# The keys' bias moved out of the key rows and into the maxima, in the second cross-attention of a Perceiver

## What was changed

The bias is left out of the keys. `key_part` goes, and one plain copy of 512 columns takes the place of its two activations. A tile of the bias by head is made in the first layer; behind the last group of the first pass TensorE multiplies the queries by it, ScalarE copies that 16x128 product to `m_t`, TensorE adds it to the turned maxima, and VectorE takes it off again in the shift that the second pass uses.

```diff
@@ -591,26 +594,18 @@
-            def key_part(slot, at):
-
-                for b in range(2):
-                    bs = slice(b * GK, (b + 1) * GK)
-                    last = act.activation(ke[slot][:, at + b * GK:at + (b + 1) * GK], ps[:, 6, bs], ACT.Identity,
-                                          bias=wx1[:, XQ1["bk"] + b:XQ1["bk"] + b + 1])
-                return last
-
             def keep_keys(g, slot, first):
...
-                key_part(slot, 0).then_inc(sem("keys1"), 1)
+                act.copy(ke[slot][:, 0:512], ps[:, 6, :]).then_inc(sem("keys1"), 1)
 
             def keep_rests(g, slot):
 
                 act.wait_ge(sem("k_rest"), g + 1)
-                key_part(slot, 512).then_inc(sem("k_lo"), 1)
+                act.copy(ke[slot][:, 512:1024], ps[:, 6, :]).then_inc(sem("k_lo"), 1)
@@ -672,6 +667,8 @@
             def pass2_1():
 
+                act.wait_ge(sem("q_psum"), 4)
+                act.copy(m_t[:], ps[0:HEADS[1], 1, 0:P]).then_inc(sem("q_kept"), 1)
                 act.wait_ge(sem("q_in"), 12 * 16)
@@ -938,8 +935,17 @@
                 keep_warm((4, 8)[layer], (5, 3)[layer])
+                if layer == 1:
+                    for b in range(DK):
+                        last = mm(ps[0:heads, 1, 0:P], bk_heads[:, b * 16:(b + 1) * 16], qt[:, b * P:(b + 1) * P], b, DK)
+                    last.then_inc(sem("q_psum"), 1)
                 pe.wait_ge(sem("max_q"), layer + 1)
-                pe.transpose(ps[0:heads, 4, 0:P], sm[:, 0:heads], ident).then_inc(sem("max_psum"), 1)
+                if layer == 0:
+                    pe.transpose(ps[0:heads, 4, 0:P], sm[:, 0:heads], ident).then_inc(sem("max_psum"), 1)
+                else:
+                    mm(ps[0:heads, 4, 0:P], sm[:, 0:heads], ident, 0, 2)
+                    pe.wait_ge(sem("q_kept"), 3)
+                    mm(ps[0:heads, 4, 0:P], ident[0:heads, 0:heads], m_t[:], 1, 2).then_inc(sem("max_psum"), 1)
@@ -1518,6 +1524,9 @@
+                link(dve.tensor_tensor(bk_heads.rearrange("p (b h) -> p b h", b=DK),
+                                       cst[:, CONST["heads1"]:CONST["heads1"] + 32].rearrange("p (b h) -> p b h", b=DK),
+                                       spread(wx1[:, XQ1["bk"]:XQ1["bk"] + DK], 16), ALU.mult))
@@ -1579,7 +1588,8 @@
-                    dve.tensor_scalar(m_n[:], ps[0:heads, 4, 0:P], -1.0, None, ALU.mult).then_inc(sem("max_t"), 1)
+                    dve.scalar_tensor_tensor(m_n[:], ps[0:heads, 4, 0:P], -1.0, m_t[:], ALU.mult, ALU.add)\
+                       .then_inc(sem("max_t"), 1)
```

More of the change, by code:

```diff
@@ L82 @@
 CONST["side"] = 458 + TOPK
-CONSTW = 458 + TOPK + 2
+CONST["heads1"] = 460 + TOPK
+CONSTW = 492 + TOPK
 LA = {"wq": 0, "wk": 512, "wv": 1024, "wo": 1536}
@@ L163, in perceiver @@
         ident = cst[:, 0:128]
+        bk_heads = sm[:, 224:256]
         def pieces(*parts):
@@ L1942, in constants @@
             np.broadcast_to(np.arange(TOPK, dtype=f)[None, :], (P, TOPK)),
-            np.where((p[:, None] % 32 // 16 == np.arange(2)[None, :]) & (p[:, None] < 96), f(1), f(0)))
+            np.where((p[:, None] % 32 // 16 == np.arange(2)[None, :]) & (p[:, None] < 96), f(1), f(0)),
+            (key_order().reshape(DK, P).T[:, :, None] // 16 == np.arange(16)[None, None, :]).reshape(P, 32).astype(f))
 def owners():
```

## The program it belongs to

```python
q = (query @ Wq + bq).reshape(B, Nq, NUM_HEADS, HEAD_DIM).transpose(0, 2, 1, 3)
k = (key @ Wk + bk).reshape(B, Nk, NUM_HEADS, HEAD_DIM).transpose(0, 2, 1, 3)
v = (value @ Wv + bv).reshape(B, Nk, NUM_HEADS, HEAD_DIM).transpose(0, 2, 1, 3)
attn = jnp.einsum('bhqd,bhkd->bhqk', q, k) * SCALE
attn = jax.nn.softmax(attn, axis=-1)
out = jnp.einsum('bhqk,bhkd->bhqd', attn, v)
```

## Baseline

| | |
|---|---|
| median of 3 runs | 1108.72 us (1107.97 to 1112.41) |
| profiled execution, its span | 1113.25 us, 1111.3 us |
| PE, ACT, DVE, POOL busy, whole span | 97%, 61%, 57%, 17% |
| 680 to 740 us: PE, DVE, ACT, POOL busy | 56.91, 55.73, 55.93, 42.35 us of 60 |
| the same stretch: DMA share, rate, granted clock | 0.74, 243 GB/s, 1.00 |
| chain of waits, 700 to 725 us, by line | ACT L598 32.0%, issue 15.5%, ACT L566 14.8%, PE L830 11.8% |

### Profiler output for the unedited kernel

The page is one execution under the profiler, slowest core; times in us unless marked ns, Lnnn a source line. Parts: engine busy times, 40 slices in busy tenths (PEclk is TensorE's granted clock), DMA queues, the critical chain, the costliest instruction groups (busy, mean ns, idle before and its releaser), DMA issues.

```text
span 1111.3 us, 29310 instructions
## 1 busy us (share of the span) xinstructions
PE 1073.9 (97%) x10316; PEld 881.9 (79%) x10316; DVE 635.2 (57%) x1068; ACT 680.0 (61%) x1198; POOL 189.3 (17%) x269
## 2 busy tenths in 40 slices
PE   9999999999999999999989999999989998999998
PEld 7887788888888888888875777777768887888873
DVE  6999544444444444444354789999984434444342
ACT  6987334343343434334331899999988897999631
POOL 0000100000000000000104667676720000000120
PEclk9999999999999999999999999999989999999998
DMA  5443700011001000100174677777768999999390
GB/s 184 141 140 117 319 30 28 28 38 28 28 28 28 28 28 30 36 28 19 66 297 150 223 253 249 241 245 244 247 207 213 231 216 202 246 241 243 93 401 6
DMA packets 73834, 161.78 MB, mean 146 GB/s; under 512 B 7697, under 2 KB 9169, under 8 KB 71633
## 3 DMA queue, kind: packets, MB, share of 16 engines
q1 hardware_dynamic: 64928, 119.06, 37.2%
q0 software_dynamic: 8880, 42.36, 10.3%
HBM read 122.57 MB, written 38.80 MB: 145 GB/s over the span
## 4 chain that ended last, share of the span: by engine, by line
PE 70%; ACT 9%; issue 8%; DVE 5%; DMA 5%; ACTq 1%; DVEq 1%; POOL 1%; SPq 0%; POOLq 0%
PE ps L773 41%; PE ps L978 8%; PE ps L1044 6%; ACT q_hk L598 6%; ACT wide L566 3%; DMA q_hk<-k_mem 3%; PE ps L830 2%; PE ps L755 1%; DMA q_le<-k_mem 1%; DVE wide L1550 1%; DVE wide L1558 1%; PE ps L834 1%; PE ps L831 1%; PE ps L833 1%; PE ps L832 1%
## 5 line engine op out<-in xcount | busy, mean ns | idle before, releaser
L1620 DVE TENSOR_TENSOR wide<-wide,probs 128x1024 f32<-128x1024 f32 x97 | 118.8, 1225 | 226.3 <-ACT probs L581 225.9
L1550 DVE TENSOR_TENSOR wide<-ps,wide 128x512 f32<-128x512 f32 (+1 forms) x194 | 184.4, 951 | 0.8 <-PE ps L773 0.8
L566 ACT CAST wide<-ps 128x512 bf16<-128x512 f32 x294 | 165.0, 609 | 11.6 <-PE ps L773 10.7
L581 ACT ACTIVATE probs<-ps 128x512 f32<-128x512 f32 x196 | 114.8, 599 | 78.8 <-PE ps L773 78.8
L773 PE MATMUL ps<-q_ha,t_ha 128*128 128x512 f32 x392 | 155.1, 396 | 1.1 <-ACT t_ha L556 1.1
L591 ACT ACTIVATE probs<-ps 128x1024 f32<-128x1024 f32 x132 | 128.3, 1025 | 26.1 <-PE ps L773 24.0
L1558 DVE TENSOR_TENSOR wide<-wide 128x512 bf16<-128x512 bf16 (+1 forms) x194 | 122.3, 630 | 19.5 <-ACT wide L566 18.9
L598 ACT ACTIVATE q_hk<-ps,wx 128x256 fp32r<-128x256 f32 x196 | 83.9, 489 | 24.8 <-PE ps L834 21.4
L576 ACT COPY weights_q<-ps 128x512 f32<-128x512 f32 x48 | 28.2, 588 | 106.2 <-PE ps L978 90.0
L773 PEld LDWEIGHTS ps<-q_ha,t_ha 128*128 128x128 f32 x392 | 74.3, 190 | 18.4 <-issue 1.5
L576 ACT COPY v_sb<-ps 128x512 f32<-128x512 f32 x50 | 29.4, 588 | 83.5 <-PE ps L773 83.5
(11 more groups left out here) (418 smaller groups left out, 2294.4 us busy)
## 6 DMA issues: line engine op xcount, KB each, us to landing
raw<-ctx_in SPq DMA_DIRECT2D x147, 256.0 KB, 2.7
k_mem<-q_hk SPq DMA_DIRECT2D x49, 512.0 KB, 3.0
v_mem<-probs SPq DMA_DIRECT2D x49, 256.0 KB, 3.4
wide<-v_mem SPq DMA_DIRECT2D x49, 256.0 KB, 5.4
q_le<-k_mem SPq DMA_DIRECT2D x34, 256.0 KB, 4.4
q_ab<-k_mem SPq DMA_DIRECT2D x32, 256.0 KB, 4.7
q_hk<-k_mem SPq DMA_DIRECT2D x32, 256.0 KB, 5.3
ring<-ex_in POOLq DMA_DIRECT2D x5, 1088.0 KB, 13.1
```

Of the source, the lines that this page charges most:

```text
L566: act.copy(half16[:, c:c + 512], ps[:, back_bank(layer, q) + u, :]).then_inc(sem(f"half{layer}"), 1)
L581: act.activation(e_keep[GT * slot + j][:, u * 512:(u + 1) * 512], ps[:, s_bank[j][u], :], ACT.Exp).then_inc(sem("exp0"), 1)
L1550: dve.tensor_tensor(r, scores, r, ALU.max).then_inc(sem(f"front{layer}"), 1)
L1620: dve.tensor_tensor(run[:, 0:1024], run[:, 0:1024], e, ALU.add).then_inc(sem("lsum"), 1)
```

## Measured

Faster: a run takes 1.6% less time than it did.

The changed kernel takes 1090.66 us (1089.54 to 1097.69, 4 runs) against 1108.35 us (1107.8 to 1112.41, 4 runs): ratio 0.9837, 95% interval 0.9807 to 0.9868, 17.7 us less.

The account below looks back on a forecast made before the run. The prediction took the ScalarE-TensorE loop through PSUM bank 6 as the limit, then VectorE. A gain of 0.27 us times 48, 13 us, less 1 to 2 us at the turn, net 11 us, gave 1098 us (1092 to 1105).

Parts of the forecast that it names:

- The loop: Second layer's first pass, ScalarE and TensorE through PSUM bank 6: claimed as the limit, with 0.54 us a group to gain.
- The other engines' floor: First pass: VectorE, idle 0.33 us a group, becomes the limit at about 3.96 us a group.
- TensorE's wait for the bank: First pass: TensorE waits 3.1 us in 14 groups for the freed bank, 0.22 us a group, limiting the gain.
- GpSimd's splits: First pass, rival: they slow VectorE's bf16 maxima further, the group stays at 4.29 us, 1112 us; slower 0.04.
- The turn: Change to the second pass: query copies wait for the product behind the warm-up, start about 829.5 us, costing 1 to 2 us.
- The slack: Turn to the second pass: 4 us of slack, so the later query copies cost hardly more than 1 to 2 us.
- one wide copy in place of a pair: Key writes: a 512-wide copy holds ScalarE 0.46 us, a pair of 256-wide activations 0.73 us; 0.27 us back per pair.

## Looking back

### Why the gain was larger than predicted

**The main cause.** The key writes lay on a loop that set the pace of the second layer's first pass: ScalarE writes the rests of a group's keys, TensorE sums the next keys into the freed PSUM bank, ScalarE writes their high part, makes two casts, and writes the rests again. Each of the two writes now holds ScalarE for 0.48 us and not 0.73 us, and a group takes 3.86 us and not 4.30. Over the pass that is 20.1 us (212.7 to 192.6 us from the first store of keys to the last maximum), and the kernel went from 1108.35 to 1090.66 us. With the two copies alone in the kernel before it took 1090.91 us, and with the biased key writes put back into the changed kernel 1110.26 us, both beside 1110.41 us of the kernel before on the same chip. So the copies are the whole gain, within some 3 us.

**The loop, right.** The prediction said that this loop bound the pass and that one wide copy in place of two activations would take 0.27 us off each write, 0.54 us a group. It was 0.25 us a write, 0.50 us a group, of which 0.44 us arrived. The missing 0.06 us fits TensorE, which had no gap left at 3.86 us.

**The other engines' floor, wrong.** This is the step that failed. The prediction took VectorE's idle time, 0.33 us a group, off the old 4.29 us and held the 3.96 us that were left for a floor; TensorE's wait for the bank, 0.22 us, stood beside it as a second limit. It then let 0.27 us of 0.54 us arrive, less than the 0.33 us that its own floor allowed, and gave no reason for the difference. Measured were 0.44 us, 21 us over 48 groups and not 13. The busy times that it read weren't fixed. VectorE was busy for 3.99 us a group before (55.73 of 60 us) and for 3.82 us after (59.38 of 60 us). Its bf16 maxima, two a group, took 902 ns in the mean before and 784 ns after, as they fall differently among GpSimd's splits; in a run with GpSimd's splits cut to one column and one product of the values left out they took 693 ns, and VectorE was busy for 3.65 us a group. TensorE too was busy for 4.08 us a group before (56.91 of 60 us) and got through the same matmuls in 3.86 us after. The prediction did name GpSimd's splits, but only as what could slow the maxima further; the maxima became shorter.

**What limits it now.** After the change TensorE was busy for all of the 60 us and VectorE for 59.4 us, and the chain of waits in that stretch names TensorE alone. Yet with two matmuls a group left out, 0.24 us of TensorE's time, a group took 3.84 us, and with GpSimd's splits cut as well, which left VectorE 2.8 us of idle time, 3.83 us. What still needs 3.83 us in that run is the loop through the bank, and TensorE's own work is near the 3.86 us at which it had no gap. So the two lie within some hundredths of each other. To speed up TensorE alone brought next to nothing; that it would be so for the loop alone is argued from this and wasn't tried.

**The turn, larger than predicted in the trace, open in the total.** The prediction gave 1 to 2 us back at the turn to the second pass. It was right about the mechanism: ScalarE's copies of the queries wait for a product of queries and bias that stands behind a warm-up on TensorE. They start 5.3 us after the last maximum (805.67 to 810.93 us). The prediction had them start at 829.5 us in the profile before, 3.4 us after the last maximum there (826.14 us). That time fits half of the warm-up's row, 8 of its 16 records (828.15 us and half of 2.34 us), but the 8 matmuls are all 16. The slack that it saw behind these copies, 4 us, was 3.35 us in its own rows, from their end (825.30 + 2.19 us) to VectorE's step at 830.84 us. So the first exact scores come 10.00 us after the last maximum instead of 7.21 us, 2.8 us later and not 1 to 2. In the total this stays open: without the turn's part the kernel took 1090.91 us, and with the turn alone 1110.26 us, 0.15 us under the kernel before, and intervals of about 3 us on each side don't resolve 2.8 us. The second pass, from the first exact scores to the end of the last product, took 211.3 us in the profile before, 205.4 us after, 204.1 us with the copies alone and 203.8 us with the turn alone, so its length alone moves by more than the turn; why it does wasn't found. The product itself is added to the maxima and taken off again in the shift, its only reader, so the second pass doesn't need it, as the run with the copies alone shows.

**What makes the write cheaper.** The prediction spoke of one wide copy in place of a pair. With each copy cut into two plain halves a group took 3.94 us and the kernel 1097.23 us, so most of the gain is the plain copy, 400 ns for 256 columns and not 489 ns. By the time a write holds ScalarE, 0.20 us of 0.25 us is the plain copy and only 0.05 us the width. Whether the bias operand or the function makes the 89 ns wasn't tried apart. The Trainium skill states, in "ScalarE: Activation LUTs", section "What ACT_TABLE_LOAD costs", that each [128,1] pointer operand, which the bias is here, adds about 93 ns to an activation; the 89 ns are near that, but don't show that the operand is the cause.

### What to carry to other kernels

When one loop sets the pace, add up its parts from hand-over to hand-over and take off what the change shortens: two holds of 0.25 us, 0.50 us of a group here, of which 0.44 us arrived. Don't take an engine's busy time, read while it waits for others, for a floor: VectorE had 0.33 us a group of idle time and TensorE 0.22 us in its wait for the bank, and a group became 0.44 us shorter all the same. Where an instruction lengthens with the timing of another engine, look for its shortest form, here 0.69 us against a mean of 902 ns. When two limits lie within some hundredths of a microsecond, the chain of waits may name one of them alone. And a bias on a ScalarE write in the inner loop is worth leaving out where, as with the keys' bias, it only adds a constant per query that can't change a softmax.

### What the runs showed of the hardware

- VectorE's maximum of two SBUF tiles of 1024 bf16 took 0.69 us undisturbed and up to 1.27 us with GpSimd's splits beside it, and GpSimd's split of `t_la` took 1045 ns in the mean before and 761 ns after, while that of `t_b` took 764 and 1081 ns. Whichever of the two started first kept its length: in the kernel before, 640 to 790 us, the 8 splits of `t_la` that began with no maximum under way took 0.74 us and the 27 others 1.06 to 1.08 us. In the kernel before the split of `t_b` often began first, and the maximum was the long one; in the kernel after the maximum began first, and the split behind it was the long one:

```profile
683.96 0.73 POOL L460 TENSOR_TENSOR t_b<-raw,t_b 64x256 fp32r<-64x256 f32 x1
684.00 1.24 DVE L1558 TENSOR_TENSOR wide<-wide 128x1024 bf16<-128x1024 bf16 x1 [0.34 <-ACT wide L566]
```

```profile
685.29 0.73 DVE L1567 TENSOR_TENSOR wide<-wide 128x1024 bf16<-128x1024 bf16 x1
...
685.54 1.08 POOL L463 TENSOR_TENSOR t_b<-raw,t_b 64x256 fp32r<-64x256 f32 x1
...
686.70 0.73 POOL L466 TENSOR_TENSOR t_la<-raw,t_ha 128x256 fp32r<-128x256 f32 x1
```

  VectorE's next instruction starts at 685.94 us, and the split ends 0.68 us after that, near its undisturbed 0.73 us. The Trainium skill says, in "SBUF — State Buffer", section "SBUF: two separate sides", that VectorE, when it reads two SBUF inputs, and GpSimd, when it reads SBUF, share a pair of ports under an exclusive lock that whoever starts first holds for the whole instruction. This trace agrees, with 0.73 and 1.08 us in that order, and 0.73 and 1.24 us where GpSimd began.
- A plain copy of 256 columns from PSUM took 400 ns, an activation with a bias column 489 ns; from the start of a copy to the start of ScalarE's next instruction it was 0.265 us for 256 columns (half of the pair's 0.53 us) and 0.48 us for 512.
